# A routed block on one Trainium2 core: the rows of two of eight experts are gathered by TensorE instead of fetched

## What was changed

For experts 0 and 1 DVE writes the one-hot tiles as fp32 (`F`) and PE multiplies `z` by them (`gather`), which gives the transposed rows in PSUM at once, with no row number, no fetch and no transpose. ACT makes the bf16 tiles `S` of these two from `F` (`one_hot_16`). Row numbers are still made for all eight, since the adds and the weights need them, in the order 2, 0, 3, 1, 4, 5, 6, 7. The filling matmuls ahead of the experts are gone. Row numbers and the weighting of the results (`weigh_rows`) now stand between the one-hot tiles in DVE's program, and two adds stand between the fetches in POOL's.

```diff
+GATHERED = 2
+ORDER = [2, 0, 3, 1, 4, 5, 6, 7]
...
-            for e in range(E0):
+            for e in (2, 3, 4, 5):
                 fetch(e)
-            for e in range(DE):
+            add_rows(0)
+            fetch(6)
+            add_rows(1)
+            fetch(7)
+            for e in range(2, DE):
                 add_rows(e)
...
+            def one_hot_16(e):
+
+                act.wait_ge(F_ready, T * (e + 1))
+                a.activation(S[:, :, e, :], F[e], ACT.Copy).then_inc(S_cast, 1)
+
             rows_turned(0)
-            rows_turned(1)
+            one_hot_16(0)
             for e in range(E0):
                 gelus(e)
-                if 3 <= e < 3 + E0 - DE:
-                    st_copy(e - 3 + DE)
+                if e == 0:
+                    rows_turned(1)
+                    one_hot_16(1)
+                    continue
+                if e == 1:
+                    rows_turned(2)
...
+            def gather(e, t0, t1):
+
+                if e == 0:
+                    pe.wait_ge(zn_ready, T)
+                for t in range(t0, t1):
+                    pe.wait_ge(F_ready, T * e + t + 1)
+                    ins = mm(bank(4 * (e % 2), 0, P), z[:, t, :], F[e][:, t, :], start=(t == 0), stop=(t == T - 1))
+                if t1 == T:
+                    ins.then_inc(xt_done, 1)
...
+            gather(0, 0, T)
+            expert_h(0)
+            slots_rows(2)
+            gather(1, 0, TB)
+            expert_y(0)
+            gather(1, TB, T)
             slots_rows(0)
-            keep_clock(KEEP["rows"], 6)
+            expert_h(1)
+            slots_rows(3)
             slots_rows(1)
-            keep_clock(KEEP["rows"], 6)
-            slots_rows(2)
-            keep_clock(KEEP["fetch"], 6)
-            turn_rows(0)
-            slots_rows(3)
-            expert_h(0)
-            turn_rows(1)
+            turn_rows(2)
+            expert_h(2)
+            expert_y(1)
             slots_rows(4)
-            for e in range(E0):
+            turn_rows(3)
+            slots_rows(5)
+            for e in range(2, E0):
                 if e + 1 < E0:
                     expert_h(e + 1)
+                if e == 3:
+                    slots_rows(7)
                 if e + 2 < E0:
                     turn_rows(e + 2)
-                if e == 0:
-                    slots_rows(5)
                 expert_y(e)
-                if e < 2:
-                    slots_rows(6 + e)
-                if 2 <= e < 2 + E0 - DE:
-                    st_turn(e - 2 + DE)
+                if e == 2:
+                    slots_rows(6)
+                if 3 <= e < 3 + E0 - DE:
+                    st_turn(e - 3 + DE)
...
+            one_hot(0, 0, T)
+            one_hot(2, 0, T)
+            one_hot(1, 0, 3)
+            row_numbers(2)
+            one_hot(1, 3, T)
+            one_hot(3, 0, TB)
+            row_numbers(0)
+            one_hot(3, TB, T)
+            one_hot(4, 0, 3)
+            row_numbers(3)
+            one_hot(4, 3, T)
+            row_numbers(1)
+            one_hot(5, 0, 3)
+            row_numbers(4)
+            one_hot(5, 3, T)
+            weigh_rows(0)
+            one_hot(6, 0, 3)
+            row_numbers(5)
+            one_hot(6, 3, T)
+            weigh_rows(1)
+            one_hot(7, 0, 3)
+            row_numbers(6)
+            one_hot(7, 3, T)
+            weigh_rows(2)
+            row_numbers(7)
+            for e in range(3, E0):
+                weigh_rows(e)
```

More of the change, by code:

```diff
@@ L170, in block_kernel @@
         y1 = part_of(T * E0 * P // 2 + (E0 - DE) * T * P // 2 + DE * P, E0 * P, "p (e d) -> p e d", e=E0)
+        F = [part_of(at, T * P, "p (t s) -> p t s", t=T) for at in (T * E0 * P // 2, T * E0 * P - T * P)]
         xin = wv[:].rearrange("p (e s) -> p e s", e=E0)
@@ L288, in block_kernel @@
         ctx_rstd = sem("ctx_rstd")
-        ones_ready = sem("ones_ready")
         x_stats = sem("x_stats")
@@ L354, in block_kernel @@
         idx_done = sem("idx_done")
+        F_ready = sem("F_ready")
+        S_cast = sem("S_cast")
         idx_ready = sem("idx_ready")
-        ids_ready = sem("ids_ready")
         z_stored = sem("z_stored")
@@ L362, in block_kernel @@
         y2_ready = sem("y2_ready")
-        zero_ready = sem("zero_ready")
         s_zeroed = sem("s_zeroed")
@@ L442, in _ @@
             rows = lambda a: a.rearrange("(t p) d -> p t d", p=P)
-            sp.wait_ge(zero_ready, 1)
+            sp.wait_ge(consts_ready, 4)
             sp.dma_start(rows(s_rows), zero[:].unsqueeze(1).broadcast_to([P, T, P])).then_inc(s_zeroed, 16)
@@ L479, in _ @@
             g = nc.gpsimd
-            g.memset(ones16[:], 1.0).then_inc(ones_ready, 1)
+            g.memset(ones16[:], 1.0).then_inc(consts_ready, 1)
             link(g.memset(ident[:], 0.0))
@@ L528, in _ @@
             g.iota(prp[:, :, :, 4], [[P, T], [0, E0]], base=0, channel_multiplier=0, allow_small_or_imprecise_dtypes=True)\
-             .then_inc(ids_ready, 1)
-            g.memset(zero[:], 0.0).then_inc(zero_ready, 1)
+             .then_inc(consts_ready, 1)
+            g.memset(zero[:], 0.0).then_inc(consts_ready, 1)
             link(g.memset(scan_keep[:], 1.0))
@@ L601, in fetch @@
             def fetch(e):
-                pool.wait_ge(idx_ready, e + 1)
-                if e == 0:
+                pool.wait_ge(idx_ready, ORDER.index(e) + 1)
+                if e == GATHERED:
                     pool.wait_ge(z_stored, 16)
-                if e >= 4:
-                    pool.wait_ge(xg_in[e % 4], 16 * (e // 4))
+                if e >= GATHERED + 4:
+                    pool.wait_ge(xg_in[e % 4], 16)
                 g.indirect_dma_start(xg[:, e, :], None, z_rows, bass.IndirectOffsetOnAxis(ap=idx[:, e:e + 1], axis=0))\
@@ L650, in _ @@
             act.dma_start(xs[:], x).then_inc(ld["x"], 16)
-            act.wait_ge(consts_ready, 1)
+            act.wait_ge(consts_ready, 2)
             a.activation(ident16[:], ident[:], ACT.Copy).then_inc(ident16_ready, 1)
@@ L790, in st_copy @@
                 a.activation(ST[:, e - DE].rearrange("p t s -> p (t s)"), bank16(3), ACT.Copy).then_inc(ST_ready, 1)
+            def one_hot_16(e):
+                act.wait_ge(F_ready, T * (e + 1))
+                a.activation(S[:, :, e, :], F[e], ACT.Copy).then_inc(S_cast, 1)
             rows_turned(0)
-            rows_turned(1)
+            one_hot_16(0)
             for e in range(E0):
                 gelus(e)
-                if 3 <= e < 3 + E0 - DE:
-                    st_copy(e - 3 + DE)
+                if e == 0:
[4 more added lines that the diff above has]
+                    rows_turned(2)
+                if 4 <= e < 4 + E0 - DE:
+                    st_copy(e - 4 + DE)
                 if e + 2 < E0:
@@ L889, in keep_clock @@
                     mm(bank(b), ones16[:], ones16[:].unsqueeze(1).broadcast_to([P, 4, P]), start=True, stop=True)
-            pe.wait_ge(ones_ready, 1)
+            pe.wait_ge(consts_ready, 1)
             keep_clock(KEEP["start"], 6)
-            pe.wait_ge(consts_ready, 1)
+            pe.wait_ge(consts_ready, 2)
             pe.wait_ge(ld["fp"], 16)
@@ L1118, in _ @@
             pe.wait_ge(prp_ready, 1)
-            pe.wait_ge(ids_ready, 1)
+            pe.wait_ge(consts_ready, 3)
             pe.wait_ge(ident16_ready, 1)
             def slots_rows(e):
-                if e >= 2:
-                    pe.wait_ge(idx_ready, e - 1)
+                n = ORDER.index(e)
+                if n >= 2:
+                    pe.wait_ge(pv_sum, n - 1)
+                if e < GATHERED:
+                    pe.wait_ge(S_cast, e + 1)
                 for t in range(T):
-                    if t % TB == 0:
-                        pe.wait_ge(S_ready, 2 * e + t // TB + 1)
-                    ins = mm(bank(2 + e % 2, 8 * (e // 2), 5), S[:, t, e, :], prp[:, t, e, :], start=(t == 0 and e < 2),
+                    if t % TB == 0 and e >= GATHERED:
+                        pe.wait_ge(S_ready, 2 * (e - GATHERED) + t // TB + 1)
+                    ins = mm(bank(2 + n % 2, 8 * (n // 2), 5), S[:, t, e, :], prp[:, t, e, :], start=(t == 0 and n < 2),
                              stop=(t == T - 1), skip_group_check=True)
                 ins.then_inc(idx_done, 1)
+            def gather(e, t0, t1):
[6 more added lines that the diff above has]
+                    ins.then_inc(xt_done, 1)
             def st_turn(e):
-                pe.wait_ge(pv_sum, 2)
+                pe.wait_ge(pv_sum, E0)
                 if e > DE:
@@ L1142, in turn_rows @@
             def turn_rows(e):
-                pe.wait_ge(xg_in[e % 4], 16 * (e // 4 + 1))
+                pe.wait_ge(xg_in[e % 4], 16 * ((e - GATHERED) // 4 + 1))
                 if e >= 2:
@@ L1631, in one_hot @@
                 for t in range(t0, t1):
+                    if e < GATHERED:
+                        v.tensor_scalar(F[e][:, t, :], slot_no[:], slot[:, t, e:e + 1], None, ALU.is_equal)\
+                         .then_inc(F_ready, 1)
```

(14 more changed lines are left out.)

## The computation

```python
route_prob = jax.nn.softmax(xf @ Ws + bs, axis=-1).T
route_vals, routes = jax.lax.top_k(route_prob, k)
xin = xf[routes]
h = jax.nn.gelu(jnp.einsum('ekd,edf->ekf', xin, W1) + b1[:, None, :])
out = jnp.einsum('ekf,efd->ekd', h, W2) + b2[:, None, :]
out = out * route_vals[..., None]
final = jnp.zeros((N, D), dtype=x.dtype).at[routes.reshape(-1)].add(out.reshape(-1, D))
```

## Where the time went without the edit

| what | value |
|---|---|
| median of 3 runs | 236.24 us (235.51 to 237.03) |
| profiled execution, its own time | 234.79 us |
| profiled execution, span in the profile | 232.6 us |
| PE busy over the span | 209.4 us (90%) |
| DVE busy over the span | 177.4 us (76%) |
| chain that ended last: PE, DVE, DMA, POOL | 50%, 28%, 8%, 5% |
| PE busy in 99.2 to 103.5 us | 3.27 of 4.30 us |
| PE busy in 112 to 122 us | 9.81 of 10.00 us |
| granted clock of PE, 97 to 127 us | 1.00 in each of six stretches |

### Profiler output for the unedited kernel

How to read it: one execution, slowest core, us unless ns; L and a number is a source line. 1 busy time by engine, 2 the same in 40 slices (tenths; PEclk the granted TensorE clock), 3 DMA queues, 4 the chain that set the end, 5 groups by cost and what they waited for, 6 DMA issues and landing times.

```text
span 232.6 us, 4182 instructions
## 1 busy us (share of the span) xinstructions
PE 209.4 (90%) x1429; PEld 157.7 (68%) x1429; DVE 177.4 (76%) x551; ACT 115.2 (50%) x228; POOL 115.5 (50%) x135
## 2 busy tenths in 40 slices
PE   7789999999989656889998798989999999999984
PEld 2566688888889322459997465758777777777752
DVE  2798798899852888897867696997899855766674
ACT  2079485465434950006891216579555554444450
POOL 5387759958982000274770240202067767767700
PEclk9999999999999999999999999999999999999999
DMA  4917681000003991011237000000000000001001
GB/s 114 341 31 204 223 310 76 1 4 0 0 0 68 428 358 55 0 34 48 30 30 192 3 0 0 3 1 1 0 0 3 1 0 0 0 16 32 0 0 45
DMA packets 11560, 15.43 MB, mean 66 GB/s; under 512 B 885, under 2 KB 10261, under 8 KB 10901
## 3 DMA queue, kind: packets, MB, share of 16 engines
q1 hardware_dynamic: 10417, 13.81, 17.8%
q0 software_dynamic: 976, 0.85, 2.6%
q10 hardware_dynamic: 148, 0.52, 0.6%
HBM read 12.74 MB, written 2.42 MB: 65 GB/s over the span
## 4 chain that ended last, share of the span: by engine, by line
PE 50%; DVE 28%; DMA 8%; POOL 5%; issue 4%; ACT 3%; DVEq 0%; POOLq 0%; ACTq 0%
PE ps L1285 6%; PE ps L1287 6%; PE ps L1286 6%; PE ps L1340 3%; PE ps L1337 3%; PE ps L1338 3%; PE ps L1325 3%; DMA xs<-in_x_dram 3%; PE ps L1042 3%; PE ps L1005 2%; DVE region L1632 2%; DVE sm L1502 2%; DVE cmp L1595 2%; PE ps L1090 2%; POOL region L574 2%
## 5 line engine op out<-in xcount | busy, mean ns | idle before, releaser
L641 POOL TENSOR_TENSOR hw_lo<-hw,hw_hi 128x512 fp32r<-128x512 f32 x28 | 35.5, 1294 | 21.8 <-ACT hw_hi L857 21.8
L876 ACT ACTIVATE sg<-ps 128x512 f32<-128x512 f32 x34 | 20.1, 595 | 31.0 <-PE ps L1287 26.4
L1836 DVE TENSOR_TENSOR hw<-region,ps 128x512 f32<-128x512 f32 x32 | 21.1, 685 | 14.7 <-PE ps L1325 13.1
L889 PE MATMUL ps<-ones 128*128 128x512 bf16 x95 | 25.6, 398 | 1.0 <-POOL ones L480 1.0
L1823 DVE TENSOR_TENSOR region<-sg,ps 128x512 f32<-128x512 f32 x34 | 23.1, 681 | 3.0 <-PE ps L1287 2.7
L857 ACT ACTIVATE hw_hi<-hw 128x512 fp32r<-128x512 f32 x32 | 18.9, 624 | 1.9 <-DVE hw L1836 1.8
L1042 PE MATMUL ps<-U,region 128*128 128x128 f32 x160 | 19.2, 275 | 0.2 <-ACT region L725 0.2
L574 POOL TENSOR_TENSOR region<-region,rc 128x1024 f32<-128x1024 f32 x8 | 15.3, 1917 | 8.1 <-DVE rc L1503 8.1
L1042 PEld LDWEIGHTS ps<-U,region 128*128 128x128 f32 x160 | 18.6, 192 | 0.4 <-issue 0.4
L1337 PE MATMUL ps<-hw_hi,dn_lo 128*128 128x512 f32 x34 | 17.2, 506 | 0.0
L725 ACT ACTIVATE region<-ps 128x512 f32<-128x512 f32 x16 | 8.7, 595 | 14.8 <-PE ps L1029 14.8
(11 more groups left out here) (311 smaller groups left out, 547.3 us busy)
## 6 DMA issues: line engine op xcount, KB each, us to landing
w1s<-in_w_dram SPq DMA_DIRECT2D x1, 2048.0 KB, 7.7
w2s<-in_w_dram SPq DMA_DIRECT2D x1, 2048.0 KB, 12.8
dn<-in_down_dram SPq DMA_DIRECT2D x1, 1088.0 KB, 9.1
gs<-in_gate_dram SPq DMA_DIRECT2D x1, 1088.0 KB, 4.9
us<-in_up_dram SPq DMA_DIRECT2D x1, 1088.0 KB, 7.4
wk<-in_w_kv_dram SPq DMA_DIRECT2D x1, 512.0 KB, 4.5
wqT<-in_wq_t_dram SPq DMA_DIRECT2D x1, 512.0 KB, 7.9
xs<-in_x_dram ACTq DMA_DIRECT2D x1, 512.0 KB, 6.9
```

What stands on the lines that cost most here:

```text
L641: g.tensor_tensor(hw_lo[:, n % 3, :], hidden(n), hw_hi[:, n % 3, :].bitcast(F32), ALU.subtract)\
L876: a.activation(sg[:, n % 2, :], bank(gate_bank(n)), ACT.Silu).then_inc(sg_ready, 1)
L889: mm(bank(b), ones16[:], ones16[:].unsqueeze(1).broadcast_to([P, 4, P]), start=True, stop=True)
L1836: v.tensor_tensor(hw[:, m % NHW, :], hu[:, n % NHU, :], bank(4 + m % 2), ALU.mult).then_inc(hw_ready, 1)
```

## On the chip

New time over old: 1.0234, so slower.

The changed kernel takes 242.33 us (240.05 to 243.82, 4 runs) against 236.34 us (4 runs) for the kernel before: the ratio is 1.0234, with a 95% interval of 1.0189 to 1.0279. It is slower by 2.3%. The ratio leaves out the run of 243.82 us, which fell in a slower state of the chip (more than 1.5% above the fastest run of the same kernel), so the loss is 5.5 us by the ratio where the medians differ by 5.99.

The account below looks back on a forecast made before the run. Bounds: PE's wait for first rows at the start, POOL's serial indirect adds at the end. The last add and second load come 3.3 us later, so the sum is +3.3 us: 239.5 us, range 235.5 to 242.

Parts of the forecast that it names:

- The head start of expert 0: At the stage's start, fp32 tiles and PE's gather without a fetch start expert 0 near 99.5 us, 4 us earlier.
- The second gather: On PE, expert 1's gather costs about 2 us: sixteen passes, by 1.13 us for eight.
- The late row numbers: On DVE, the first fetched expert's row number moves from 98.60 to about 101.3 us, row number 7 from 110.17 to near 118.
- PE's waits: Among the fetched experts, late row numbers and tiles make PE wait about a microsecond three times.
- The last add, and what follows it: On POOL, fetch 7 precedes adds 2, 3 and 4; the last add leaves near 123.5 us, 3.3 us later, the second load too.
- The other side: If DVE and fetches keep pace, 4 us less 2 stay: end 2 us earlier, 234.2 us; faster by over 1% had 0.17.

## Afterwards

### Why the prediction was right in direction and short in size

**What made the kernel slower.** The change gives expert 0 its rows 3.6 us sooner and then makes the other six experts' rows later. The sum that ends the stage begins 35.78 us after the first one-hot tile instead of 30.00. With fetches that need no row number and with DVE's tiles written ahead of the row numbers it waits for, and nothing else altered (the six experts then get other rows), it begins at 31.94: 3.84 of the lost 5.78 us, two thirds, come from these hand-overs between engines that each keep to the order of their program (DVE's tile, PE's sums, DVE's row number, POOL's fetch, PE's transpose). These are readings of one profile each; of the time, by the ratios, 2.3 of 5.5 us came back. Either alone gives back less: 2.06 us for the fetches, 1.29 for the tiles, since the other wait then takes its place. The other 1.94 us are read from the trace and not tested: the last add still leaves 1.16 us later than before, as two fetches stand between the adds in POOL's queue and stretch the five adds from 8.25 to 10.63 us, and its landing and the load take 0.78 us longer. The filling matmuls that the change dropped are no cause within the stage: the granted clock was 1.00 in each stretch of 2 us from 92 to 134 us of the changed kernel, as before. DVE's added work (sixteen fp32 tiles, 8 in 1.66 us where 8 bf16 ones took 1.39: some 0.5 us, an estimate) was not tried by itself; it is in the run with both edits too.

**The head start of expert 0.** Predicted: products near 99.5 us, 4 us sooner. Measured: 3.13 us after the first tile instead of 6.70, so 3.57 sooner. This step held, with the fp32 tile at 0.21 us (1.66 us for 8; 0.23 estimated). It was worth little: expert 1's second product begins 11.52 us after the first tile (109.15) against 12.09 before, so of 3.6 us ahead 0.6 is left one expert later.

**The second gather.** Predicted: about 2 us of PE. The rows show 1.21 and 1.06 us. With seven of its eight products left out, and the fetches by fixed numbers in both kernels, the sum came 0.66 us sooner. So most of it did not reach the sum. The prediction set these 2 us against the head start and not into its sum, which counts the adds alone.

**The late row numbers.** Predicted: the first near 101.3, the last near 118. Measured: 102.11 and 118.11, or 4.48 and 20.48 us after the first tile, which is 101.28 and 117.28 on the clock of the kernel before. This step held.

**PE's waits.** Predicted: about a microsecond, three times. Measured: 0.47 and 0.32 for tiles at 111 us, 0.56 for a fetch at 113.4, 0.66 and 0.32 for tiles at 116 to 117, and 0.34 for a fetch at 122.8, in all 2.7 us: shorter and more of them. A wait that was not named stands beside them, 0.84 at 108.15 for ACT, whose copy of expert 2's rows stands behind a gelu.

**The last add, and what follows it: the step that failed.** Predicted: it leaves near 123.5, 3.3 us late, "and the second load with it", which made the whole sum +3.3 us. Two terms were too small. First, fetch 7 was taken to leave when its row number came, but POOL was at add 1 until 119.82 (118.23 and 1.59), so fetch 7 left at 120.12, two microseconds after the number of 118.11. From there to the last add it took 5.33 us, much as predicted (118 to 123.5), so that queue is the whole of this miss; the last add left 4.46 us late, not 3.3. Second, landing and load were taken as unchanged, and took 4.14 and 3.71 us instead of 3.62 and 2.91: 1.3 us more. 4.46 and 1.32 are the 5.78 us of the stage.

**The time.** 239.5 us was predicted with a range up to 242; the median is 242.33, a third of a microsecond above it, and the ratio of 1.0234 on the 236.24 us that the prediction started from is 241.8, just inside. So the direction held and the size was short by two fifths: 3.3 us were forecast, 5.5 were lost by the ratio. The stage accounts for 5.78 us in the profiles. The clock of PE stands beside it: the run of the changed kernel with a mean granted clock of 1.000 took 240.05 us, runs with 0.979 and 0.963 took 242.04 and 242.63, and the profiled execution of the kernel before, at 1.00 in every stretch read, took 234.79. At full clock, by one run of each, the difference is thus 5.3 us. The profile of the changed kernel has a dip to 0.50 behind PE's wait of 2.5 us for the sum, and the stage behind it took 23.56 us instead of 22.66. With ten filling matmuls in that wait the profile had no dip there and 22.66 us, but the time did not fall (ratio 1.0231 beside 1.0234), so what the dips add to the medians stays open.

**The other side.** The prediction's strongest way to a faster kernel was that DVE and the fetches keep pace, with 234.2 us. Made to keep pace by fixed numbers for the fetches and tiles ahead of the row numbers, the kernel still took 238.87 us, 1.0138 times the one before, and the sum still began 1.94 us late, 1.16 of it in POOL's queue.

### What to carry to other kernels

A head start for the first item of a pipeline is worth what reaches the last item: follow it to the end of the stage, item by item, before it is counted. Where engines keep to the order of their programs, put work that is ready ahead of work that waits for another engine, and look for pairs of waits in the trace that point at each other. POOL here served its indirect DMAs one at a time, eight of them from 113.64 to 125.45 us: sum the issues of such a queue from the first that is held to the last that counts, with what each must see landed first. What it would bring to keep other requests out from between those that end the stage was not tried.

### What the runs showed of the hardware that was not expected

An indirect add of the same size took 3.62 us to land before, and 4.0 to 4.5 us as the last of its chain in all seven later kernels (4.14 in the changed one, 4.03 with DVE's tiles written first, 4.25 with that and fixed numbers for the fetches); the load behind it took 2.91 us before, and 3.71, 3.95 and 3.05 in these three. In the kernel before and in the changed one the load of `s_rows` began while the last add was landing (121.71 and 126.67 us), so that overlap alone doesn't tell them apart; why they differ was not tried.

The granted clock fell to 0.50 between 88 and 90 us in the profile of the changed kernel, among matmuls that are the same in both kernels and had the same waits between them (0.64 us, and one of 1.13 just ahead), and stayed at 1.00 up to 94 us in the kernel before and in three of the other profiles; in the remaining three it fell between 88 and 94 us. The Trainium skill says of this gate (TensorE: Matmul & The Clock Gate, "What's actually happening") that its window runs free and that the point of change varies from run to run. The runs agree on the second: the same program had mean granted clocks of 1.000, 0.979 and 0.963. The window itself shows in none of them.
